# The first attention of a two-layer transformer block: scores computed twice, the exponentials made in turned form

## The diff under test

The first attention gets a function of its own, without loops. The scores are made once as before, for the maximum alone (`find_high`), all four strips together. The 16 maxima of each row are transposed (`turn_high`), and the scores are made again with keys on the partitions (`turned_scores`): 16 matmuls of 32 rows, and 16 more with a matrix of minus ones that subtract the maximum in PSUM. Four exponentials of 128x512 then read PSUM and write what the values' matmuls take. The sums come from 16 more matmuls with a stationary of ones (`values`), VectorE takes the reciprocal of a 128x128 tile and multiplies the output by it. The matrix of minus ones (128x512 float32) is one more load that the phase waits for. All eight PSUM banks are shared: the output accumulates in `o_ps`, which is the bank of the third strip's scores.

```diff
@@ -88,7 +88,7 @@
 
             for dst, src in [(k.wq0[:, :], w["wq0"]), (k.wk0[:, :], w["wk0"]), (k.wv0[:, :], w["wv0"]), (k.bqkv0[:, :], w["bqkv0"]),
                              (k.headmask[:, :], w["headmask"]), (k.wo0[:, :, :], w["wo0"]),
-                             (k.bo0[:, :], w["bo0"].partition_broadcast(128))]:
+                             (k.bo0[:, :], w["bo0"].partition_broadcast(128)), (k.minus[:, :, :], w["minus"])]:
                 sp.dma_start(dst, src).then_inc(k.att0_in, 16)
 
         @block.scalar
...
 
 
+def attention0_phase(nc, k, w):
...
+    scale = float(np.float32(1.0) / np.sqrt(np.float32(DK)))
+    gate = 0
+    NW = 8
...
+        qT = [t.sb(f"qT{i}", [128, S]) for i in range(2)]
+        kraw = [t.sb(f"kraw{i}", [128, S]) for i in range(2)]
+        km = [t.sb(f"km{i}", [128, G, S]) for i in range(2)]
+        v = [t.sb(f"v{i}", [128, G, U, G, DK]) for i in range(4)]
+        high = [t.sb(f"high{i}", [128, U, 32]) for i in range(2)]
+        highT = [t.sb(f"highT{i}", [128, S]) for i in range(2)]
+        e = [t.sb(f"e{i}", [128, U, G, S]) for i in range(2)]
+        inv = t.sb("inv", [128, S])
+        oT = [t.sb(f"oT{i}", [128, S]) for i in range(2)]
+        ones = t.sb("ones", [128, G, G, DK])
+
+        sc_ps = [t.ps(f"sc_ps{i}", [128, G, S]) for i in range(U)]
+        st_ps = [t.ps(f"st_ps{i}", [128, G, S]) for i in range(U)]
+        kv_ps, y_ps, o_ps = sc_ps[0], sc_ps[1], sc_ps[2]
+        q_ps, xt_ps, ht_ps, bo_ps = st_ps
...
+        @block.tensor
+        def _(pe):
+            def scores(b):
+
+                pe.wait_ge(q_ready, b + 1)
+                pe.wait_ge(k_ready, b + 1)
+                pe.wait_ge(v_ready, b + 1)
+                if b:
+                    pe.wait_ge(high_ready, U * b)
+                if b >= 3:
+                    pe.wait_ge(o_ready, b - 2)
+                if b >= 4:
+                    pe.wait_ge(x_ready, b - 3)
+                for g in range(U):
+                    strip = slice(32 * g, 32 * g + 32)
+                    mm = nc.tensor.matmul(sc_ps[g][:, :, :].rearrange("p a b -> p (a b)"), qT[b % 2][strip, :],
+                                          km[b % 2][strip, :, :].rearrange("p a b -> p (a b)"), start=True, stop=True)
+                mm.then_inc(sc_made, 1)
+
+            def turned_scores(b):
+
+                pe.wait_ge(highT_ready, b + 1)
+                pe.wait_ge(q_ready, min(b + 2, B))
+                pe.wait_ge(xnT_ready, min(b + 3, B))
+                pe.wait_ge(exp_done, U * b) if b else pe.wait_ge(bo_full, 1)
+                for hh in range(G):
+                    for g in range(U):
+                        strip = slice(32 * g, 32 * g + 32)
+                        nc.tensor.matmul(st_ps[g][:, hh, :], km[b % 2][strip, hh, :], qT[b % 2][strip, :], start=True, stop=False)
+                    for g in range(U):
+                        strip = slice(32 * g, 32 * g + 32)
+                        mm = nc.tensor.matmul(st_ps[g][:, hh, :], k.minus[strip, hh, :], highT[b % 2][strip, :], start=False, stop=True)
+                mm.then_inc(st_made, 1)
+
+            def project_out(b):
+                pe.wait_ge(o_ready, b + 1)
+                if b + 3 < B:
+                    pe.wait_ge(high_ready, U * (b + 3) + 2)
+                nc.tensor.matmul(y_ps[:, 0, :], oT[b % 2][:, :], k.wo0[:, 0, :], start=True, stop=True).then_inc(y_made, 1)
+
+            def project_kv(b):
+                pe.wait_ge(ctx_in[b % 4], 16 * (b // 4 + 1))
+                if b:
+                    pe.wait_ge(high_ready, U * (b - 1) + 1)
+                nc.tensor.matmul(kv_ps[:, 0, :], k.wk0[:, :], ctxT[b % 4][:, :], start=True, stop=True)
+                nc.tensor.matmul(kv_ps[:, 1, :], ctxT[b % 4][:, :], k.wv0[:, :], start=True, stop=True).then_inc(kv_made, 1)
...
+            def project_q(b):
+                pe.wait_ge(xnT_ready, b + 1)
+                if b >= 2:
+                    pe.wait_ge(exp_done, U * (b - 2) + 1)
+                elif b:
+                    pe.wait_ge(q_ready, b)
+                nc.tensor.matmul(q_ps[:, 0, :], k.wq0[:, :], xnT[b % 2][:, :], start=True, stop=True).then_inc(q_made, 1)
...
+            def values(b):
+
+                pe.wait_ge(exp_done, U * (b + 1))
+                pe.wait_ge(v_ready, b + 1)
+                if b + 2 < B:
+                    pe.wait_ge(high_ready, U * (b + 2) + 3)
+                elif b:
+                    pe.wait_ge(o_ready, b)
+                for stationary, c in ((v[b % 4], 0), (ones, 1)):
+                    for hh in range(G):
+                        for u in range(U):
+                            of = v[b % 4][:, hh, u, :, :] if c == 0 else ones[:, hh, :, :]
+                            mm = nc.tensor.matmul(o_ps[32 * u:32 * u + 32, c, :], of.rearrange("p a b -> p (a b)"),
+                                                  e[b % 2][:, u, hh, :], start=(hh == 0), stop=(hh == G - 1))
+                mm.then_inc(o_made, 1)
...
+            def turn_high(b):
+                pe.wait_ge(high_ready, U * (b + 1))
+                if b:
+                    pe.wait_ge(exp_done, U * (b - 1) + 3)
+                nc.tensor.transpose(ht_ps[:, 0, :], high[b % 2][:, :, :].rearrange("p a b -> p (a b)"),
+                                    k.ident[:, :]).then_inc(highT_made, 1)
...
+            for b in range(-4, B + 1):
+                if 0 <= b + 2 < B:
+                    scores(b + 2)
+                if 0 <= b + 1 < B:
+                    turned_scores(b + 1)
+                if 0 <= b - 1:
+                    project_out(b - 1)
+                if 0 <= b + 3 < B:
+                    project_kv(b + 3)
+                    project_q(b + 3)
+                if 0 <= b < B:
+                    values(b)
+                if b + 4 < B:
+                    turn_x(b + 4)
+                if 0 <= b + 2 < B:
+                    turn_high(b + 2)
+
+        @block.scalar
+        def _(act):
+            def exponentials(b, g):
+                act.wait_ge(st_made, b + 1)
+                if b >= 2:
+                    act.wait_ge(o_made, b - 1)
+                nc.scalar.activation(e[b % 2][:, g, :, :], st_ps[g][:, :, :], ACT.Exp).then_inc(exp_done, 1)
...
+            def take_kv(b):
+                act.wait_ge(kv_made, b + 1)
+                if b >= 2:
+                    act.wait_ge(k_ready, b - 1)
+                nc.scalar.activation(kraw[b % 2][:, :], kv_ps[:, 0, :], ACT.Identity, bias=k.bqkv0[:, 1:2]).then_inc(kraw_ready, 1)
+                act.wait_ge(zeros_set, 4)
+                if b >= 4:
+                    act.wait_ge(o_made, b - 3)
+                dst = v[b % 4][:, :, :, :, :].rearrange("p h u c d -> p (h u c d)")
+                out = bass.AP(tensor=dst.tensor, offset=dst.offset, ap=[dst.ap[0], [D + DK, G], [G * DK, U], [1, DK]])
+                nc.scalar.activation(out, kv_ps[:, 1, :].rearrange("p (u h d) -> p h u d", u=U, h=G), ACT.Copy).then_inc(v_ready, 1)
+
+            def take_q(b):
...
+            act.wait_ge(bq_ready, 1)
+            for b in range(-4, B):
+                here = 0 <= b + 1 < B
+                if here:
+                    exponentials(b + 1, 0)
+                    exponentials(b + 1, 1)
+                if 0 <= b + 3 < B:
+                    take_kv(b + 3)
+                if here:
+                    exponentials(b + 1, 2)
+                if 0 <= b + 3 < B:
+                    take_q(b + 3)
+                if here:
+                    exponentials(b + 1, 3)
+                if b + 4 < B:
+                    take_xT(b + 4)
+                if 0 <= b + 2 < B:
+                    take_highT(b + 2)
+
...
+            for i in range(4):
+                nc.gpsimd.memset(v[i][:, :, :, :, :], 0.0).then_inc(zeros_set, 1)
+            for i in range(2):
+                nc.gpsimd.memset(high[i][:, :, :], 0.0).then_inc(zeros_set, 1)
+
+            pool.wait_ge(var_ready, 1)
...
+            pool.wait_ge(bo_full, 1)
+            nc.gpsimd.tensor_scalar(k.bo0[:, :], k.bo0[:, :], k.tg[:, gate:gate + 1], None, ALU.mult).then_inc(base_own, 1)
+            pool.wait_ge(base_own, 1)
+
...
+            for b in range(B):
+                pool.wait_ge(kraw_ready, b + 1)
+                if b >= 2:
+                    pool.wait_ge(st_made, b - 1)
+                nc.gpsimd.tensor_tensor(km[b % 2][:, :, :], rows(kraw[b % 2][:, :], G), wide(k.headmask[:, :], S),
+                                        ALU.mult).then_inc(k_ready, 1)
+                if 2 <= b < 2 + GROUPS:
+                    add_base(b - 2)
+
+        @block.vector
...
+            def find_high(b, g):
+                dve.wait_ge(sc_made, b + 1)
+                if b >= 2:
+                    dve.wait_ge(highT_made, b - 1)
+                V.tensor_reduce(high[b % 2][:, g, 0:G], sc_ps[g][:, :, :], AX, ALU.max).then_inc(high_ready, 1)
+
+            def invert(b):
+                dve.wait_ge(o_made, b + 1)
```

(163 more changed lines are left out.)

## The program it belongs to

```python
x = x + tanh(g_xattn[0]) * xattn0(layernorm(x), ctx, ctx)   # the change is here
x = x + tanh(g_ffn[0])   * ffn0(layernorm(x))
x = x + tanh(g_xattn[1]) * xattn1(layernorm(x), ctx, ctx)
x = x + tanh(g_ffn[1])   * ffn1(layernorm(x))

# xattn0
Q, K, V = heads(q @ Wq.T + bq), heads(k @ Wk.T + bk), heads(v @ Wv.T + bv)   # (16, 16, 128, 8)
attn = softmax(Q @ K.T / sqrt(8), axis=-1)
out = unheads(attn @ V) @ Wo.T + bo
```

## The kernel as it stood

| what | value |
|---|---|
| median of 3 runs | 700.77 us (698.78 to 701.9) |
| the profiled execution: its time, its span | 701.72 us, 699.9 us |
| busy over the span: PE, PEld, DVE, ACT, POOL | 563.6, 464.7, 355.5, 383.9, 292.3 us |
| stretch 50.00 to 134.20 (inside the first attention): PE, DVE, ACT, POOL busy | 75.28, 71.40, 72.52, 56.70 us of 84.20 |
| first matmul of the first attention | starts at 12.53 us |
| one ACT copy of 128x512 from PSUM (`att_qT`, second attention) | 592 ns |
| one GpSimd multiply of 128x512 (`att_probs`) | 1,040 ns |

### Profiler output for the unedited kernel

The page is one execution under the profiler, slowest core; times in us unless marked ns, Lnnn a source line. Parts: engine busy times, 40 slices in busy tenths (PEclk is TensorE's granted clock), DMA queues, the critical chain, the costliest instruction groups (busy, mean ns, idle before and its releaser), DMA issues. The chain is left out here.

```text
span 699.9 us, 15835 instructions
## 1 busy us (share of the span) xinstructions
PE 563.6 (81%) x4546; PEld 464.7 (66%) x4547; DVE 355.5 (51%) x939; ACT 383.9 (55%) x1494; POOL 292.3 (42%) x297
## 2 busy tenths in 40 slices
PE   2798988967991899950899999999999995502996
PEld 1355555546670799950888888888888884502995
DVE  3468888863620144424465555655655663430553
ACT  1678888833431343310676777777767773120663
POOL 3756666632476244444532222222222223053344
PEclk9999999985996899995889999999999999555999
DMA  3011221307011222223010101011010500013231
GB/s 90 4 54 54 76 79 53 125 2 193 20 50 53 52 70 71 72 68 95 5 50 6 51 5 51 21 35 49 4 49 4 177 1 8 1 68 113 62 97 46
DMA packets 32362, 38.17 MB, mean 55 GB/s; under 512 B 7104, under 2 KB 24896, under 8 KB 31776
## 3 DMA queue, kind: packets, MB, share of 16 engines
q1 hardware_dynamic: 28544, 29.33, 14.4%
q0 software_dynamic: 3776, 8.31, 3.3%
HBM read 29.32 MB, written 13.92 MB: 62 GB/s over the span
## 5 line engine op out<-in xcount | busy, mean ns | idle before, releaser
L614 POOL TENSOR_TENSOR att_probs<-att_probs,att_inv 128x512 f32<-128x512 f32 x128 | 133.0, 1040 | 218.4 <-DVE att_inv L694 218.4
L518 ACT ACTIVATE att_probs<-att_probs,att_low 128x128 f32<-128x128 f32 x256 | 98.9, 391 | 0.0
L518 ACT ACTIVATE att_probs<-att_sc_ps,att_low 128x128 f32<-128x128 f32 x256 | 90.0, 378 | 8.2 <-DVE att_low L668 8.1
L336 PE MATMUL att_t_ps<-kept_ident,att_probs 128*128 128x128 f32 x512 | 82.7, 286 | 12.4 <-DVE att_pT L689 12.4
L336 PEld LDWEIGHTS att_t_ps<-kept_ident,att_probs 128*128 128x128 f32 x512 | 60.0, 146 | 41.7 <-issue 26.2
L671 DVE SCALAR_TENSOR_TENSOR att_probs<-att_sc_ps,att_bias 128x512 f32<-128x512 f32 x64 | 44.2, 691 | 80.4 <-PE att_sc_ps L326 73.5
L1104 ACT ACTIVATE ffn_xt<-ffn_bank 128x128 f32<-128x128 f32 x62 | 17.2, 277 | 103.5 <-PE ffn_bank L1024 102.8
L1153 POOL DMA_INDIRECT slots<-ffn_rowbuf,ffn_slot x48 | 48.9, 1019 | 55.3 <-ACT ffn_rowbuf L1081 21.2
L1036 PE MATMUL ffn_bank<-ffn_xt,ffn_upw 128*128 128x128 f32 x496 | 69.9, 286 | 1.7 <-ACT ffn_xt L1104 1.5
L326 PE MATMUL att_sc_ps<-att_ctxT,att_qT 128*128 128x128 f32 x512 | 69.9, 280 | 0.5 <-DVE att_probs L671 0.5
L1046 PE MATMUL ffn_bank<-kept_wdn,ffn_hT 128*128 x496 | 67.3, 279 | 0.4 <-ACT ffn_hT L1117 0.2
(11 more groups left out here) (163 smaller groups left out, 1000.8 us busy)
## 6 DMA issues: line engine op xcount, KB each, us to landing
kept_wup<-in_up SPq DMA_DIRECT2D x16, 256.0 KB, 2.9
kept_wdn<-in_down SPq DMA_DIRECT2D x16, 256.0 KB, 3.2
ffn_xin<-slots SPq DMA_DIRECT2D x23, 128.5 KB, 2.2
ffn_xin<-slots SPq DMA_DIRECT2D x39, 65.0 KB
slots<-in_padding SPq DMA_DIRECT2D x8, 260.0 KB, 3.8
slots<-in_padding SPq DMA_DIRECT2D x8, 257.0 KB, 3.7
att_ctxT<-in_ctxT SPq DMA_DIRECT2D x32, 64.0 KB, 1.7
ffn_z<-outs SPq DMA_DIRECT2D x8, 256.0 KB, 4.6
```

What stands on the lines that cost most here:

```text
L336: mm = nc.tensor.transpose(t_ps[g % TB][:, hh, :], probs[U * q + g][:, hh, :], k.ident[:, :])
L518: last = nc.scalar.activation(p[:, hh, :], src[:, hh, :], ACT.Exp, bias=low[U * q + g][:, hh:hh + 1], scale=-1.0, accum_out=total[U * q + ...
L614: nc.gpsimd.tensor_tensor(p, p, wide(inv[U * q + g][:, :], S), ALU.mult).then_inc(probs_ready, 1)
```

## On the chip

New time over old: 0.994, so faster.

The changed kernel takes 695.76 us (median of 8 runs, 694.59 to 698.46), beside 700.5 us before (8 runs, 698.7 to 701.9). The ratio is 0.994, with a 95% interval of 0.9921 to 0.9959: about 4.7 us, where 13.8 were forecast. The profiled execution after has a span of 693.0 us.

What follows compares the result with a forecast made beforehand. It took TensorE, with ScalarE and VectorE, to bound the first attention, then a new wait. First finish at 40 us, thirteen batches of 7.1 and a 7 us drain end at 139 instead of 155: 687 us, 8 in 10 between 672 and 702.

Steps and rivals of the forecast that it cites:

- the size of TensorE's work: First attention, per batch: transposes and two score-strip pairs go, new matmuls come; TensorE's sum falls 0.7 us, 6.7 to about 6.0.
- waiting for the bank: First attention, after the values: TensorE waits for reciprocal and multiply before the next batch's scores; 0.7 to 1.5 us allowed.
- The prices of the new parts: TensorE, per batch: four score strips 1.1 us; value matmuls, ones and turned scores 1.2 plus 3.5; transposed maxima 0.2.
- The strongest way to a slower end: Weight loads of the 32 turned matmuls don't overlap between strips: 3 us more a batch, 33 us in all, 733 us.
- The first finish: First batch's end in the first attention: 40 us instead of 43.2, as the slow normalisation ahead of it goes.
- The 1.7 us that a load and more memsets were to cost: Start of the kernel: one load and four more memsets add about 1.7 us.
- The end: First attention, behind thirteen full batches: a drain of 7 us, with the attention ending at 139 us instead of 155.
- The phases behind the attention: Everything after the first attention keeps its time.

## Review

### Why the prediction was right on the direction and wrong on the size

- **The main cause of the small gain.** The kernel was forecast at 687 us and took 695.76, 0.6% less than before. TensorE's work falls, but a new wait in series with it takes the gain back: the output accumulates in the PSUM bank that the next batch's scores need. Between the end of the values and the next scores VectorE makes a reciprocal of 128x128 (957 ns) and a product (268 ns); after its two transposes TensorE idles for another 1.24 us in a batch, 16.3 us in all. In a full batch TensorE works 0.4 us less and idles 0.4 us more (1.24 instead of 0.8), and so it takes 7.68 us, beside 7.65 before. When a copy of 425 ns freed the bank first, the wait fell to 0.38 us, the batch to 6.81 us, and the kernel from 0.994 to 0.9799 of the time before (687.07 us).
- **The step that failed is the size of TensorE's work.** A batch was forecast at 7.1 us: 6.0 of work and 1.1 of waiting for the bank. It took 6.44 and 1.24. The wait was seen, and its allowance of 0.7 to 1.5 us holds the measured one. For the work the forecast took out 2.8 us for the sixteen transposes and 2.7 for the two pairs of score strips, 5.5 us together, from the busy times of these groups over 10 to 115 us. By the distances between starts in a full batch they held TensorE for 2.0 and 2.2 us, 4.2 together, so 1.3 us too much was taken out; new parts that came out about 0.7 us cheaper (4.1 instead of 4.8) hid some of that. Two things were in the groups' times. That stretch holds the slow start: all eight groups of TensorE come to about 8.8 us a batch over it, and to 7.9 inside 50.00 to 134.20 us. And the groups' records overlap: in that same inner stretch all of TensorE was busy for only 75.28/84.20 x 7.65 = 6.84 us a batch. Measured by this busy time the change is from 6.84 to 70.30/84.20 x 7.7 = 6.43 us, 0.4 and not 0.7. Besides, the forecast set out from 7.45 us, a mean over the start and the end; the pace of a full batch was 7.65. Thirteen batches of 7.68 instead of 7.1 us are 7.5 us.
- **The prices of the new parts were right or better.** Four strips of scores take 1.14 us (forecast 1.1), the turned scores with the subtraction 1.92 us (2.3), values and ones 1.88 us (2.3). The strongest way to a slower end, weight loads that don't overlap between strips, didn't happen: a step of four strips, with eight matmul records, starts every 0.22 us.
- **The first finish was forecast at 40 us and came at 43.0** (43.2 before), 3.0 us late. The 1.7 us that a load and more memsets were to cost did not show: the first scores start at 19.13 us, beside 19.36 before. What did not come is the gain behind them, for which the forecast gave no sum. The start has no batch to fill the waits with: scores, maxima, transpose, turned scores and exponentials follow one another. TensorE is also slow there: the first two sets of plain scores take 2.09 us each, where later ones take 1.14, and the first turned scores 2.6 us (26.76 to 29.34) instead of 1.92, an estimate of 2.6 us in all. The rows of before showed this slowness, and the kernel before had it too; whether it is what the forecast left out stays open, as no run was made for it.
- **The end was forecast at 7 us** beyond thirteen full batches, without a sum for it, and took 105.0 - 13 x 7.68 = 5.2 us, 1.8 us less, which hid some of the other misses. Together 3.0 + 7.5 - 1.8 = 8.7 us, the distance between the forecast 139.3 us (unrounded) and the measured 148.0 us of the last finish. An end at 139.3 instead of 154.9 us would have given 685 us; the 687 forecast is 2 us above its own sum. The phases behind the attention kept their time, as forecast (544.7 and 544.6 us).
- **Where the gain that there is comes from.** It isn't the pace of the batches. At the 13th finish the changed kernel is 0.76 us behind (135.46 beside 134.70 us); the last three batches take 12.6 us instead of 20.2. The forecast had its 15.6 us from three places: 3.2 at the start, 13 x 0.35 = 4.6 from the pace, and 7.9 at the end, where 7 us stand for two batches of 7.45. The first gave 0.2 us, the pace nothing, and the end alone carried the direction.

### What to carry to other kernels

When a rewrite fills all eight PSUM banks, write down for each bank who has to read it before the next writer may start: here one shared bank cost 1.24 us a batch, as much as the rewrite had to win (7.65 us a batch before, 6.44 of work after), and a copy of 425 ns to SBUF, with the slow operation behind it, made the batch 0.87 us shorter. Moving a tile to another bank moves the waits: with the output in a bank of the turned scores the full batch fell to 6.92 us, and still the kernel got only to 0.987 of the time before, as new waits showed at the start and at the end. And take a stage's work from the distances between starts in one steady turn of the loop, not from busy times of groups, which overlap and here also held the slow start.

### What the runs showed of the hardware that was not expected

- A reciprocal of 128 columns costs VectorE 957 ns, a product of the same shape 268 ns, a copy of twice the columns 425 ns. The reciprocal of 4 columns, 169 ns, gave no sign of it. The Trainium skill, on its page "VectorE: DVE Perf Modes" (section "First, the fixed hardware budget"), says that the reciprocal is an iterative divide with a repeat count of 8. The trace agrees only in that it is far dearer a column (957 ns beside 268 for the same 128 columns); it does not show the count.
- Matmuls of 32 rows in four strips overlap as fully as those of 32 columns: in both, four of them, with their weight loads, start about every 0.22 us (the eight steps of the turned scores take 1.92 us, the eight of values and ones 1.88). The Trainium skill, on its page "TensorE: Matmul & The Clock Gate" (part 3, on packing small matmuls), says that weight loads overlap with running matmuls only where the row group differs. The trace shows the overlap, with eight loads in 0.35 us beside the matmuls of the step before, but not the "only": the first load of the key projection starts at 96.53 us while the matmuls of the output projection run from 96.31 to 96.80 by the profile, and both fill all 128 rows.
- With the output in another bank, TensorE was busy for 1.41 us in the 3.20 us from 30.0, and the granted clock of the next 3.20 us was 0.52, about the 1.2 GHz level; the scores in it took 2.09 us instead of 1.14. The columns are stretch, its length, busy us and count of PE, PEld, DVE, ACT and POOL, granted TensorE clock, DMA share, GB/s:

```profile
30.00:33.20 3.20, 1.41 (x18) 0.94 (x11) 0.00 (x0) 2.75 (x7) 1.41 (x2) 1.00 0.07 20
33.20:36.40 3.20, 3.14 (x26) 1.88 (x30) 0.41 (x1) 0.49 (x2) 0.85 (x1) 0.52 0.00 0
```

- The first scores of the phase take 2.09 us in every one of these kernels, the one before among them, although the granted clock of that stretch reads 1.00. What halves the speed there stays open; no run was made for it.
